# Expert rows fetched and placed by index inside the experts' stage, with slot lists from one-hot products and derived second statistics

### Which function is being tuned?

```python
x = x + _L0_ffn_ref(_layernorm(x, axis=-1)[None], L0_ffn_Wr, L0_ffn_br, ...)[0]

def _L0_ffn_ref(x, Wr, br, ln_g, ln_b, W1, b1, W2, b2):
    xt = x.reshape(N, D)                                   # D = 256, 8 experts, hidden 1024
    probs = jax.nn.softmax(xt @ Wr + br, axis=-1)
    top_p, top_idx = jax.lax.top_k(probs, 2)
    weights = top_p / top_p.sum(axis=-1, keepdims=True)
    mu = xt.mean(axis=-1, keepdims=True)
    var = ((xt - mu) ** 2).mean(axis=-1, keepdims=True)
    xn = (xt - mu) * jax.lax.rsqrt(var + LN_EPS)
    xe = xn[None, :, :] * ln_g[:, None, :] + ln_b[:, None, :]
    h = jax.nn.gelu(jnp.einsum('end,edh->enh', xe, W1) + b1[:, None, :], approximate=False)
    y = jnp.einsum('enh,ehd->end', h, W2) + b2[:, None, :]
    y_tok = jnp.transpose(y, (1, 0, 2))
    sel = jnp.take_along_axis(y_tok, top_idx[:, :, None], axis=1)
    return (weights[:, :, None] * sel).sum(axis=1).reshape(B, S, D)
```

### Which lines change?

`st4` goes: the second statistics are worked out from the first in `st3` (`again`), as the first normalization leaves mean 0 and a known variance. The loads ahead move to SyncE's queue in `gt0`. In `route`, ScalarE scales the rows and SyncE stores them plainly to DRAM, in row order; VectorE builds two one-hot matrices for each choice, and TensorE multiplies them into lists by slot: the row to fetch, the place of the result, the weight. In `moe`, GpSimd fetches each tile's rows and places its results by these lists, two indirect DMAs a tile, and the weight is applied as the result leaves PSUM. `comb` loads the two result arrays plainly and adds them; the bias product moves there from `route`. The filling with zeros goes.

```diff
 class Stats: (finish)
         nc.vector.reciprocal(self.rstd, self.std[:])
+        if self.again is not None:
+            nc.vector.drain()
+            nc.vector.tensor_tensor(var[:], var[:], self.rstd, ALU.mult)
+            nc.vector.drain()
+            nc.vector.tensor_tensor(var[:], var[:], self.rstd, ALU.mult).then_inc(self.var_ready, 1)
+            dve.wait_ge(self.std_ready, 2)
+            nc.vector.reciprocal(self.again, self.std[:])
...
-def stage_gates(nc, m, name, PR, E, GATE, PICK):
+def stage_gates(nc, m, name, PR, E, GATE, PICK, ahead, ahead_in):
+        @block.sync
+        def _(sp):
+            for dst, src in ahead:
+                sp.dma_start(dst, src).then_inc(ahead_in, 16)
...
 def stage_experts:
-            for k in range(parts.shape[1]):
-                sp.dma_start(parts[:, k, :], zero[:]).then_inc(filled, 16)
-            sp.wait_ge(filled, 16 * parts.shape[1])
...
 def stage_route:
         @block.sync
         def _(sp):
-            sm.load(sp)
+            for k in range(T // U):
+                sp.wait_ge(normed, k + 1)
+                tile_dma(sp, m.XR[k * U * R:(k + 1) * U * R].rearrange("(t p) d -> p t d", p=R), XN[:, k * U:(k + 1) * U, :], rows_out)
+            sp.wait_ge(rows_out, 32 * (T // U))
         @block.scalar
         def _(act):
-            sm.move(act)
+            for t in range(T):
+                last = nc.scalar.activation(XN[:, t, :], XN[:, t, :], ACT.Identity, scale=AGAIN[:, t:t + 1])
+                if t % U == U - 1:
+                    last.then_inc(normed, 1)
...
+            for c in range(2):
+                pe.wait_ge(placed, c + 1)
+                for t in range(T):
+                    last = nc.tensor.matmul(psi[:, 0, 0:2 * NT], inlane[:, c, t, :], intile[:, c, t].rearrange("p x j -> p (x j)"),
+                                            start=(c == 0 and t == 0), stop=(c == 1 and t == T - 1))
+            last.then_inc(listed, 1)
...
-            for t in range(T):
-                last = nc.vector.tensor_scalar(XN[:, t, :], XN[:, t, :], MEAN[:, t:t + 1], RSTD[:, t:t + 1], ALU.subtract, ALU.mult)
-            last.then_inc(normed, 1)
...
+            floor_div(nc, lane[:], best[:], ET)
+            nc.vector.scalar_tensor_tensor(out=best[:], in0=lane[:], scalar=-float(ET), in1=best[:], op0=ALU.mult, op1=ALU.add)
+            drain()
+            for c in range(2):
+                tile, value = intile[:, c, :, 0, :], m.place1[0:R].rearrange("p (c t) -> p c t", c=2)[:, c, :]
+                tiles, lanes = [R, T, NT], [R, T, ET]
+                nc.vector.tensor_tensor(tile, lane[:, c, :].unsqueeze(2).to_broadcast(tiles), m.iota[0:R, 0:NT].unsqueeze(1).to_broadcast(tiles), ALU.is_equal)
+                nc.vector.tensor_tensor(inlane[:, c], best[:, c, :].unsqueeze(2).to_broadcast(lanes), m.iota[0:R, 0:ET].unsqueeze(1).to_broadcast(lanes), ALU.is_equal)
+                drain()
+                nc.vector.tensor_tensor(intile[:, c, :, 1, :], tile, gate[:, c, :].unsqueeze(2).to_broadcast(tiles), ALU.mult)
+                drain()
+                nc.vector.tensor_tensor(tile, tile, value.unsqueeze(2).to_broadcast(tiles), ALU.mult).then_inc(placed, 1)
...
-            for t in range(T):
-                for j in range(2):
-                    nc.gpsimd.indirect_dma_start(out=m.XR, out_offset=bass.IndirectOffsetOnAxis(ap=IDX[:, j, t:t + 1], axis=0),
-                                                 in_=XN[:, t, :], in_offset=None).then_inc(scattered, 16)
...
 def stage_routed:
-                sp.dma_start(xin[:, j % IN], m.XR[j * ET:(j + 1) * ET]).then_inc(x_in[j % IN], 16)
-                store(j)
                 if j + IN < NT:
+                    sp.wait_ge(y_full, j + 1)
                     small_parts(j + IN)
+        @block.gpsimd
+        def _(pool):
+            def fetch(j):
+                nc.gpsimd.indirect_dma_start(out=xin[:, j % IN], out_offset=None, in_=m.XR,
+                                             in_offset=bass.IndirectOffsetOnAxis(ap=TOKEN[:, j:j + 1], axis=0)).then_inc(x_in[j % IN], 16)
+            def place(j):
+                pool.wait_ge(y_ready, j + 1)
+                nc.gpsimd.indirect_dma_start(out=m.YR, out_offset=bass.IndirectOffsetOnAxis(ap=PLACE[:, j:j + 1], axis=0),
+                                             in_=ys[:, j % 2], in_offset=None).then_inc(y_out[j % 2], 16)
+            for j in range(IN):
+                fetch(j)
+            for j in range(NT):
+                place(j)
+                if j + IN < NT:
+                    fetch(j + IN)
...
-                nc.vector.tensor_copy(ys[:, j % 2, :], psy[:, j % 2, 0:D]).then_inc(y_ready, 1)
+                nc.vector.tensor_scalar(ys[:, j % 2, :], psy[:, j % 2, 0:D], WGT[:, j:j + 1], None, ALU.mult).then_inc(y_ready, 1)
...
 def stage_combine:
+            sm.load(sp)
+            for g in groups:
+                for c in range(2):
+                    tile_dma(sp, yb[:, c, g, :], results[:, c, g, :], y_in)
...
-            for n in range(2 * T):
-                if n >= RING:
-                    pool.wait_ge(used, n - RING + 1)
-                nc.gpsimd.indirect_dma_start(out=yb[:, n % RING, :], out_offset=None, in_=m.YR,
-                                             in_offset=bass.IndirectOffsetOnAxis(ap=IDX[:, n % 2, n // 2:n // 2 + 1], axis=0)).then_inc(y_in[n % RING], 16)
...
+            sm.add(dve)
+            nc.vector.drain()
+            dve.wait_ge(y_in, 64 * len(groups))
+            for n, g in enumerate(groups):
+                for c in range(2):
+                    nc.vector.tensor_tensor(X[:, g, :], X[:, g, :], yb[:, c, g, :], ALU.add)
                     nc.vector.drain()
+                for t in range(T)[g]:
                     sums.take(t, X[:, t, :])
             sums.finish(dve)
```

More of the change, by code:

```diff
@@ L465, with __init__ @@
 class Stats:
-    def __init__(self, nc, s, mean, rstd):
-        self.nc, self.mean, self.rstd = nc, mean, rstd
+    def __init__(self, nc, s, mean, rstd, again=None):
+        self.nc, self.mean, self.rstd, self.again = nc, mean, rstd, again
         self.st = s.sb("st", [R, T, 6])
@@ L491, in finish, with stage_stats @@
         nc.vector.reciprocal(self.rstd, self.std[:])
+        if self.again is not None:
[5 more added lines that the diff above has]
+            nc.vector.reciprocal(self.again, self.std[:])
     def root(self, act):
-        act.wait_ge(self.var_ready, 1)
-        self.nc.scalar.activation(self.std[:], self.var[:], ACT.Sqrt, bias=self.eps[:, 0:1]).then_inc(self.std_ready, 1)
-def stage_stats(nc, name, rows, mean, rstd, rows_in=None, ahead=(), ahead_in=None):
+        for n in range(1 if self.again is None else 2):
+            act.wait_ge(self.var_ready, n + 1)
+            self.nc.scalar.activation(self.std[:], self.var[:], ACT.Sqrt, bias=self.eps[:, 0:1]).then_inc(self.std_ready, 1)
+def stage_stats(nc, name, rows, mean, rstd, rows_in=None, again=None):
     with Stage(nc, name) as s:
@@ L502, in stage_stats @@
             s.sems.append(rows_in)
-        sums = Stats(nc, s, mean, rstd)
+        sums = Stats(nc, s, mean, rstd, again)
         block = s.block()
@@ L515, in _ @@
         def _(act):
-            for dst, src in ahead:
-                act.dma_start(dst, src).then_inc(ahead_in, 16)
             sums.root(act)
@@ L1647, with stage_experts @@
 HALVES = [(0, H0), (H0, GROUP - H0)]
-def stage_experts(nc, m, name, E, xT, gain_shift, w1, b1, w2, GATE, X, fill):
+def stage_experts(nc, m, name, E, xT, gain_shift, w1, b1, w2, GATE, X):
     HID = 1024
@@ L1663, in stage_experts @@
             gb = s.sb("gb", [P, E + 1, 4])
-        zero = s.sb("zero", [P, 2048])
-        zeroed, filled = s.sem("zeroed"), s.sem("filled")
         small_in = s.sem("small_in")
@@ L1683, in _ @@
                     sp.dma_start(wb[:, p], w2[ds(e, 1)].rearrange("o (c p) n -> p (o c) n", p=P)).then_inc(w_in[p], 16)
-            sp.wait_ge(zeroed, 1)
-            parts = fill.rearrange("(p k r) d -> p k (r d)", p=P, r=8)
-            for k in range(parts.shape[1]):
-                sp.dma_start(parts[:, k, :], zero[:]).then_inc(filled, 16)
-            sp.wait_ge(filled, 16 * parts.shape[1])
-        @block.gpsimd
-        def _(pool):
-            nc.gpsimd.memset(zero[:], 0.0).then_inc(zeroed, 1)
         @block.tensor
@@ L1780, with stage_route @@
 FAR = float(2 ** 20)
-def stage_route(nc, m, XN, MEAN, RSTD, GATE, PICK, IDX, WGT, EID, b2, X):
+RESULTS = 2 * N + SLOTS
+def stage_route(nc, m, XN, AGAIN, GATE, PICK, TOKEN, PLACE, WGT, EID):
     E = 8
@@ L1793, in stage_route @@
         best, eid = s.sb("best", [R, 2, T]), s.sb("eid", [1, NT])
-        ps = s.ps("ps", 2)
-        counted, normed, routed, scattered = [s.sem(x) for x in ("counted", "normed", "routed", "scattered")]
-        sm = SmallProduct(nc, s, m, GATE.rearrange("p e t -> p t e"), E, [(0, b2)], X)
+        gate, lane = s.sb("gate", [R, 2, T]), s.sb("lane", [R, 2, T])
```

(97 more changed lines are left out.)

### What does the profiler show before the change?

The page is one execution under the profiler, slowest core; times in us unless marked ns, Lnnn a source line. Parts: engine busy times, 40 slices in busy tenths (PEclk is TensorE's granted clock), DMA queues, the critical chain, the costliest instruction groups (busy, mean ns, idle before and its releaser), DMA issues. The chain is left out here.

```text
span 5336.7 us, 91286 instructions
## 1 busy us (share of the span) xinstructions
PE 4535.1 (85%) x33942; PEld 4121.6 (77%) x33942; DVE 3198.2 (60%) x2773; ACT 2849.9 (53%) x3865; POOL 1473.4 (28%) x1158
## 2 busy tenths in 40 slices
PE   1554769999999629992979999997999999789989
PEld 1443447999999619991569999996999999778755
DVE  4896230788888521114458888862888888355333
ACT  0563322677777404431237787771777877344332
POOL 3001000122222040004016666660466666200000
PEclk9877769899999759996989999998999999899989
DMA  2583010333333045552024444422444344354100
GB/s 48 98 139 64 5 72 13 89 99 95 92 98 95 28 123 179 181 169 60 25 77 103 103 102 103 103 69 73 106 106 106 97 106 105 86 141 117 40 16 20
DMA packets 212208, 473.47 MB, mean 89 GB/s; under 512 B 117707, under 2 KB 160017, under 8 KB 188980
## 3 DMA queue, kind: packets, MB, share of 16 engines
q1 hardware_dynamic: 180420, 433.19, 31.6%
q0 software_dynamic: 22720, 27.06, 2.4%
q10 hardware_dynamic: 8736, 8.39, 0.5%
HBM read 388.23 MB, written 80.15 MB: 88 GB/s over the span
## 5 line engine op out<-in xcount | busy, mean ns | idle before, releaser
L1115 PE MATMUL g2a_pso<-HX,g2a_wt 125*125 125x129 f32 x5000 | 603.0, 274 | 6.1 <-ACT g2a_wt L999 3.3
L1115 PE MATMUL g1a_pso<-HX,g1a_wt 125*125 125x129 f32 x5000 | 602.8, 274 | 4.4 <-ACT g1a_wt L999 3.3
L1115 PE MATMUL g0a_pso<-HX,g0a_wt 125*125 125x65 f32 x5000 | 595.7, 274 | 5.8 <-ACT g0a_wt L999 3.3
L1115 PEld LDWEIGHTS g0a_pso<-HX,g0a_wt 125*125 125x125 f32 x5000 | 585.8, 193 | 6.3 <-ACT g0a_wt L999 3.5
L1115 PEld LDWEIGHTS g2a_pso<-HX,g2a_wt 125*125 125x125 f32 x5000 | 576.7, 189 | 6.5 <-ACT g2a_wt L999 3.5
L1115 PEld LDWEIGHTS g1a_pso<-HX,g1a_wt 125*125 125x125 f32 x5000 | 576.5, 189 | 4.9 <-ACT g1a_wt L999 3.5
L999 ACT ACTIVATE g0a_wt<-g0a_pst 125x1000 f32<-125x1000 f32 (+1 forms) x300 | 312.3, 1041 | 199.4 <-PE g0a_pst L1102 199.4
L932 DVE SCALAR_TENSOR_TENSOR g0a_x<-g0a_als,g0a_cd,HX 125x3125 f32<-125x3125 f32 x100 | 347.5, 3475 | 111.4 <-PE g0a_pst L1102 102.2
L932 DVE SCALAR_TENSOR_TENSOR g1a_x<-g1a_als,g1a_cd,g1a_as 125x3125 f32<-125x3125 f32 x100 | 358.5, 3585 | 81.1 <-PE g1a_pst L1102 70.9
L932 DVE SCALAR_TENSOR_TENSOR g2a_x<-g2a_als,g2a_cd,g2a_as 125x3125 f32<-125x3125 f32 x100 | 358.3, 3583 | 79.7 <-PE g2a_pst L1102 69.6
L999 ACT ACTIVATE g2a_wt<-g2a_pst 125x1000 f32<-125x1000 f32 (+1 forms) x300 | 312.4, 1041 | 169.2 <-PE g2a_pst L1102 169.2
(11 more groups left out here) (434 smaller groups left out, 8199.6 us busy)
## 6 DMA issues: line engine op xcount, KB each, us to landing
g0a_nl<-lowered SPq DMA_DIRECT2D x50, 1367.2 KB
g1a_nl<-lowered SPq DMA_DIRECT2D x50, 1367.2 KB
g2a_nl<-lowered SPq DMA_DIRECT2D x50, 1367.2 KB
moe_wa<-in_L_ffn_W SPq DMA_DIRECT2D x56, 1024.0 KB, 4.9
lowered<-counts_nl SPq DMA_DIRECT2D x25, 1367.2 KB
g3a_nl<-lowered SPq DMA_DIRECT2D x25, 1367.2 KB
g0a_nl<-lowered SPq DMA_DIRECT2D x50, 158.7 KB
g1a_nl<-lowered SPq DMA_DIRECT2D x50, 158.7 KB
```

What stands on the lines that cost most here:

```text
L1115: last = nc.tensor.matmul(pso[0:R, unit(q, 0, k) % 2, 0:F + 1], wt[:, side, j * R:(j + 1) * R], HX[:, a, q * HG + k % HG, :], start=(a == ...
```

### How fast was the old version?

| what | time |
| --- | --- |
| median of 3 runs | 5342.97 us |
| the profiled execution's own time | 5338.39 us |
| its span | 5336.7 us |
| TensorE busy in the span | 4535.1 us (85%) |
| `gt0`, first to last VectorE row (0.57 us long) | 1840.52 to 1858.81 us |
| `st4`, first VectorE row | 1860.24 us |
| `route`, first VectorE row; first load of `moe` | 1883.30; 1989.24 us |
| bias products' additions in `route` (25) | 1907.21 to 1929.86 us |
| two neighbouring tiles' first products in `moe` | 2386.25; 2393.28 us |
| `comb`, first gather; first row of the next stage | 2407.98; 2491.90 us |
| expert weights, a 1024 KB load, issue to landing | 4.9 us (median) |
| DMA traffic in the slices within `moe` | 179, 181, 169 GB/s |

### What was predicted before the run?

The prediction took one serial stretch of barrier-ended stages as the bound, so shortening a stage shortens the run: -23 + 3 - 62 - 18 + 14 = -86 us, giving 5257 us, range 5230 to 5295.

### Did it help?

Run time went down by 1.5%.

The kernel takes 5261.18 us, median of 4 runs (5247.48 to 5264.06), against 5341.85 us of the kernel before, run beside it (4 runs): 80.7 us less, a ratio of 0.9847 (95% interval 0.9823 to 0.9872).

The account below looks back on a forecast made before the run.

Parts of the forecast that it names:

- the combination: Combination stage, 84 us paced by 50 gathers: plain loads, then additions and statistics, 18 us less.
- the tiles' stage: Experts' tiles, bound by TensorE at about 7 us a tile: 10 us for late fetches and 4 us more.
- The routing stage: Routing: 9.2 us of normalization and 85 us of scatters go, one-hot sets and products come; 106 to about 44 us.
- The second statistics: Second statistics stage: about 23 us go; derived root adds some 2 us, loads on SyncE perhaps 1 to 2 us.
- Their price: Routing, VectorE: 3475 ns for 3125 elements, so two one-hot sets of 3200 + 3 x 1400 elements about 16 us.
- The plain store of the rows: Routing stage: the fall to about 44 us holds if this store keeps up behind the weights.
- 40 us for loading two result arrays with the bias products under it, then 26 us of additions and statistics: Combination stage: these two steps replace the 84 us paced by 50 gathers, 18 us less.
- 4.1 us: Tiles' stage: time from a gather's issue on an idle queue until its tile is usable.
- the 6.4 us of the sum: Tiles' stage: copy 0.8 us, placement 1.5 us, fetch 4.1 us, against about 7 us until TensorE turns the tile.
- 10 us had been put: Tiles' stage: allowance for fetches queued behind placements on GpSimd arriving late beside the weight traffic.
- 1 us on every second of 56 tiles: Tiles' stage: a fetch beside the weight traffic can be 1 us late on every second tile; 10 us put for it.
- 4 us for a slower first fetch and last placement: Tiles' stage, its start and end: 4 us added beside the 10 us for late fetches.

### Why the total was right and two of its terms were not

The forecast was 5257 us (5230 to 5295), as a sum of -86 us; measured were 5261.18 us, 80.7 us less. That the total came out so close is in part luck: two terms missed in opposite directions, the combination by 8.6 us and the tiles' stage by 14.3 us.

**Main cause.** The 50 scatters of the routing stage and the 50 gathers of the combination stood in stages where GpSimd's 1.5 us for each was the last thing to end. The last two of each, from the timeline of the kernel before:

```profile
1981.10 1.19 POOL L1886 DMA_INDIRECT routed_rows<-XN,IDX  x1 [0.30 <-issue]
1982.59 1.19 POOL L1886 DMA_INDIRECT routed_rows<-XN,IDX  x1 [0.31 <-issue]
...
2482.19 1.29 POOL L2032 DMA_INDIRECT comb_yb<-expert_rows,IDX  x1 [0.30 <-issue]
2483.78 1.21 POOL L2032 DMA_INDIRECT comb_yb<-expert_rows,IDX  x1 [0.30 <-issue]
```

The routing stage's other work, the additions of the bias products, had ended at 1930.7 us. The change takes indirect DMAs out of both stages and puts 112 of them into the tiles' stage, beside TensorE's 407 us. The kernel before with the scatters left out and plain loads in place of the gathers took 5275.93 us, against 5348.9 us beside it (ratio 0.9858, 0.9842 to 0.9875): its routing stage fell from 106.0 to 49.1 us and its combination from 83.9 to 61.2 us, together 79.6 us. With the whole change they fell by 64.3 and 26.6 us. The tiles' stage gave 28.3 us of it back.

**The second statistics: right.** It was said that their stage would go, 23 us, and that deriving the root and moving the weight loads would cost 3 us. With this part alone the kernel's stages from the first statistics to the routing stage took 66.3 instead of 86.1 us, 19.8 us less, and the run 0.9973 of before (0.9963 to 0.9984).

**The routing stage: right in its total.** 62 us less were forecast, 106 to 44 us, and 64.3 us measured, 106.0 to 41.7 us. The terms written out for it add up to 41 us and not to 44: 106 less 9.2 less 85, and 16, 7 and 6 us that come. Two of them missed and cancelled: the work ahead of the first one-hot set took 15.4 us where 12 were left, the products and the stage's end 9.6 us where 13 were put. The one-hot sets took 16.7 us. Their price, taken from another stage's VectorE row of 3475 ns for 3125 elements, fitted: the one-hot matrix of 3200 elements took 3.48 us, those of 1400 elements 1.62 us. The plain store of the rows was no limit: the stage ended with the lists, on VectorE.

**The combination: mis-sized, in our favour.** The step was "40 us for loading two result arrays with the bias products under it, then 26 us of additions and statistics". The loads had landed after 28 us, at 226 GB/s, and the bias additions ended 2 us later, so the additions began after 30 us; the rest took 27 us. The stage fell by 26.6 us instead of 18 us. No row was given for the 40 us; for the 6.4 MB of the two arrays they are 160 GB/s. The 169 to 181 GB/s seen in the profile during the tiles' stage was what that stage asked for, at a DMA share of about 0.53, and not what the queues could carry.

**The tiles' stage: mis-sized, against us.** Two steps failed.

- "4.1 us" for a gathered tile to be usable was read on an idle queue and carried over to one that works beside the weight loads. The chain is 0.8 us from the copy to the placement, 1.3 us to the fetch, and then the time to the turn: 6.1 us at the tile looked at, 5.2 us in the median of the 39 tiles that TensorE waited for. Over all 52 tiles fetched behind a placement it was 7.4 us in the median and up to 9.0 us, against the 6.4 us of the sum and the 6.8 us after which TensorE comes to the turn when the fetch is early. The stretch from the first hidden product to the last copy grew from 407.2 to 425.5 us, where 10 us had been put; 1 us on every second of 56 tiles, as it was said, would have been 28 us. With the fetch issued ahead of the placement, and nothing else changed, the stretch took 406.9 us and the run 5247.57 us. So the mechanism forecast, a fetch behind a placement, is this loss but for about 1 us, by which the first hidden product took longer at a lower granted clock; the transfers themselves cost TensorE nothing that shows.
- "4 us for a slower first fetch and last placement" missed the end. The first fetch cost 0.5 us more than before. At the end the placements had landed about 2.5 us after the last one's issue began, and GpSimd then drained for 9.2 us before the barrier; from the last copy to the next stage it took 13.4 us, where it had been 4.0 us. With the early fetch and drains between the tiles as well, the last drain took 0.37 us, this end 4.6 us, and the one run 5238.9 us. What the drain clears is not shown.

The Trainium skill's page "Perfetto Trace Analysis", section "DMA Instruction — SWDGE (GPSIMD)", says that the profile ends such an instruction when its descriptors are written, not when the data have moved. The trace agrees: a fetch's row lasts 0.96 us, while its tile was turned 6.1 us after the row began.

The Trainium skill's page "DMA: Bandwidth & Descriptors", section "Anatomy of one DMA — SWDGE (gpsimd) path", gives about 2.0 us and the bytes at 436 GB/s for one such DMA; for a tile of 128 KB that makes an estimate of 2.3 us. The trace agrees roughly for the stage's first fetch, issued on idle queues: 2.86 us from its issue at 1914.71 us to the turn. The 39 later ones that TensorE waited for, beside loads of 1 MB, were turned 5.0 to 6.9 us after their issue, so such a figure is a lower bound there.

### What carries over to other kernels?

Data-dependent transfers belong into the stage whose bound engine leaves GpSimd free, but there the order of its queue sets when buffers come: put what is needed next ahead of what can wait. A landing time read on an idle queue isn't one beside heavy loads; take it from the busy stage, or leave a whole period of slack. A bandwidth seen in a stage that another engine bounds is demand, not a limit.

### What did the runs show of the hardware that was not expected?

A GpSimd drain after 112 indirect DMAs took 9.2 us although all had landed, and ended 11.9 us after the start of the last one's issue; with a drain in every eighth tile the last took 0.37 us and the others 3.2 to 3.6 us, hidden under TensorE's work. After 50 scatters it took 1.0 us and ended 5.0 us after the start of the last one's issue; after 50 gathers it ended 4.8 us after it. And the plain loads of the combination moved 226 GB/s while the profile before had shown no slice above 181 GB/s.
